# Direct loads of expert weights in chunks of 8192 bytes, ordered by DMA engine

**Profile.** How to read it: one execution, slowest core, us unless ns; L and a number is a source line. 1 busy time by engine, 2 the same in 40 slices (tenths; PEclk the granted TensorE clock), 3 DMA queues, 4 the chain that set the end, 5 groups by cost and what they waited for, 6 DMA issues and landing times.

```text
span 2471.3 us, 39891 instructions; the slowest of 8 cores (2436.6 to 2471.3 us)
## 1 busy us (share of the span) xinstructions
PE 2117.9 (86%) x12905; PEld 1205.6 (49%) x12905; DVE 941.5 (38%) x2004; ACT 977.2 (40%) x1949; POOL 548.2 (22%) x645
## 2 busy tenths in 40 slices
PE   3679799988898989989998989898998899887791
PEld 3545445644464547444554456444644464443340
DVE  7614242334224332434242422343243324342177
ACT  6614344344424442445344433444253434443000
POOL 0112222222222222222222222222222222221100
PEclk9889999999999999999999999999999999998896
DMA  9899999999999999999999999999989999999999
GB/s 283 191 186 174 182 165 180 180 181 170 180 181 172 182 171 181 173 183 174 183 159 179 183 182 177 165 173 184 179 158 183 169 176 177 183 166 232 246 269 341
DMA packets 107927, 466.63 MB, mean 189 GB/s; under 512 B 49744, under 2 KB 52432, under 8 KB 78160
## 3 DMA queue, kind: packets, MB, share of 16 engines
q0 software_dynamic: 92304, 386.20, 88.2%
q1 hardware_dynamic: 10256, 63.97, 7.9%
q10 hardware_dynamic: 5168, 13.92, 1.5%
HBM read 1371.56 MB, written 82.31 MB: 588 GB/s over the span
## 4 chain that ended last, share of the span: by engine, by line
PE 58%; DMA 24%; DVE 6%; ACT 5%; issue 4%; DVEq 2%; ACTq 1%; POOL 0%; SPq 0%; POOLq 0%
PE PM L582 20%; DMA ring<-wall 17%; PE PA L504 11%; PE PM L604 11%; PE PA L472 8%; DMA y4b<-y_scr 3%; DMA wend<-watt 2%; PE PM L561 1%; DVE resid L1133 1%; ACT sl L718 1%; PE PA L537 1%; PE PA L522 1%; PE PA L524 1%; ACT sl L716 1%; DVE gs L1099 1%
## 5 line engine op out<-in xcount | busy, mean ns | idle before, releaser
L582 PE MATMUL PM<-ring,xT 128*128 128x384 bf16 x4096 | 730.2, 333 | 67.8 <-DMA ring<-wall 57.5
L582 PEld LDWEIGHTS PM<-ring,xT 128*128 128x128 bf16 x4096 | 403.3, 100 | 354.9 <-issue 103.5
L604 PE MATMUL PM<-ring,hT 128*128 128x512 bf16 x1536 | 398.3, 414 | 61.8 <-DVE hT L1222 26.3
L1246 POOL DMA_INDIRECT ring<-wall,widx x192 | 196.8, 1025 | 782.2 <-PE PM L582 400.2
L504 PE MATMUL PA<-xnT,wring 128*128 128x512 bf16 x1536 | 347.5, 379 | 0.0
L716 ACT ACTIVATE sl<-gs 128x192 f32<-128x192 f32 x256 | 92.9, 363 | 594.0 <-DVE gs L1099 592.9
L604 PEld LDWEIGHTS PM<-ring,hT 128*128 128x128 bf16 x1536 | 156.7, 105 | 266.0 <-issue 130.4
L1099 DVE TENSOR_SCALAR gs<-PM 128x192 f32<-128x192 f32 x256 | 91.4, 357 | 438.3 <-PE PM L582 436.5
L1106 DVE TENSOR_TENSOR gs<-gs,sl 128x192 f32<-128x192 f32 x256 | 91.7, 358 | 417.4 <-ACT sl L720 417.4
L1240 POOL DMA_DIRECT2D ring<-wall x190 | 107.4, 565 | 617.7 <-PE PM L604 299.9
L472 PE MATMUL PA<-wring,xnT 128*128 128x256 bf16 x2048 | 237.3, 275 | 0.0
(11 more groups left out here) (145 smaller groups left out, 1942.4 us busy)
## 6 DMA issues: line engine op xcount, KB each, us to landing
ring<-wall POOLq DMA_DIRECT2D x190, 1536.0 KB, 19.3
y4b<-y_scr SPq DMA_DIRECT2D x15, 2048.0 KB, 19.5
wring<-watt POOLq DMA_DIRECT2D x56, 512.0 KB, 13.0
xstage<-x_tiles SPq DMA_DIRECT2D x16, 1024.0 KB, 19.5
resid<-x_tiles SPq DMA_DIRECT2D x1, 8192.0 KB, 52.6
out<-resid ACTq DMA_DIRECT2D x15, 512.0 KB, 16.6
xn_scr<-xn_tmp ACTq DMA_DIRECT2D x8, 512.0 KB, 26.6
wend<-watt POOLq DMA_DIRECT2D x8, 512.0 KB, 40.8
```

Of the source, the lines that this page charges most:

```text
L582: mm = tensor.matmul(out=PM[bank][:, 0:384], lhsT=xT[b % 2][:, k * P:(k + 1) * P], rhs=buf[:, k * 384:(k + 1) * 384], start=(k == 0), stop ...
L604: mm = tensor.matmul(out=PM[bank][:], lhsT=hT[:, j * P:(j + 1) * P], rhs=buf[:, j * 1024 + c * 512: j * 1024 + (c + 1) * 512], start=(j == ...
L1246: gpsimd.indirect_dma_start(out=ring[n % NR][:], out_offset=None, in_=wall_d[:], in_offset=bass.IndirectOffsetOnAxis(ap=widx[:, i * 33 + e ...
```

**Old kernel.**

| what | value |
|---|---|
| time, median of three | 2500.98 us |
| span of the profiled execution, slowest core | 2471.3 us |
| spans of the 8 cores | 2436.6 to 2471.3 us |
| TensorE matmuls busy | 2117.9 us (86%) |
| VectorE, ScalarE, GpSimd busy | 941.5, 977.2, 548.2 us |
| DMA packets, bytes | 107927, 466.63 MB |
| HBM read over the span | 1371.56 MB |
| direct loads of `ring` | 190, of 1536 KB written each |

**Reference program.**

```python
xn = layernorm(x)
# attention: 16 heads of 128, rotary embedding, RMS norm of q and k, causal softmax
# experts: 32 of them, the 4 best of each token
gate_up = einsum('td,edf->tef', xn, gate_up_proj)   # [32, 2048, 1536]
g, u = split(gate_up, 2)
next_states = einsum('tef,efd->ted', u * silu(g), down_proj)   # [32, 768, 2048]
x = x + attention(xn) + (next_states * router_weights).sum(experts)
```

**Modification.** The host makes a second copy of the expert weights, `wchk`. Its rows of 6144 values are cut in three chunks of 2048 (8192 bytes), and the chunks of the same place of sixteen rows lie beside each other. A direct load reads from this copy. Its outermost index `a`, of sixteen values, goes with partitions 8a to 8a + 7. What lands in `ring`, and where, is as before. The indirect loads, and the last two pieces of the last expert, still read `wall`.

```diff
+CHK = 2048
...
+    wchk_d = nc.dram_tensor("wchk", [NE * NPC, 8 * PW // CHK, 16, CHK], F32, kind="ExternalInput")
...
-            gpsimd.dma_start(out=ring[n % NR][:],
-                             in_=wall_d[n * P:(n + 1) * P, :].rearrange("(b a) f -> a b f", a=16)
-                             ).then_inc(r_in[n % NR], 16)
+            gpsimd.dma_start(out=ring[n % NR][:].rearrange("p (c f) -> p c f", f=CHK),
+                             in_=wchk_d[n].rearrange("s a f -> a s f")).then_inc(r_in[n % NR], 16)
...
-    return pieces.reshape(NE * NPC * P, PW)
+    chunks = np.concatenate([w, d], axis=1).reshape(NE * NPC, 16, 8, PW // CHK, CHK).transpose(0, 2, 3, 1, 4)
+    chunks = np.ascontiguousarray(chunks).reshape(NE * NPC, 8 * PW // CHK, 16, CHK)
+    return pieces.reshape(NE * NPC * P, PW), chunks
```

More of the change, by code:

```diff
@@ L1470, in make_in_maps @@
     gate = np.ascontiguousarray(gate)
-    wall = _expert_pieces(np.asarray(L0_ffn_gate_up_proj, dtype=np.float32),
-                          np.asarray(L0_ffn_down_proj, dtype=np.float32))
+    wall, wchk = _expert_pieces(np.asarray(L0_ffn_gate_up_proj, dtype=np.float32),
+                                np.asarray(L0_ffn_down_proj, dtype=np.float32))
     rtc, routec = _route_tables()
@@ L1480, in make_in_maps @@
         in_maps.append(dict(
-            x_tiles=np.ascontiguousarray(xs[blocks]), watt=watt, gate=gate, wall=wall, rtc=rtc, routec=routec,
+            x_tiles=np.ascontiguousarray(xs[blocks]), watt=watt, gate=gate, wall=wall, wchk=wchk, rtc=rtc, routec=routec,
             rope=rope[par], maskm=masks[par], constb=constb, fconst=fconst))
```

**Effect.** The kernel now needs 0.51% more time.

| | before | after |
|---|---|---|
| time, median of 22 executions each | 2498.15 us | 2511.07 us |
| ratio, with its 95% interval | | 1.0051 (1.0039 to 1.0062) |
| span of the profiled execution | 2471.3 us | 2509.2 us |
| spans of the 8 cores | 2436.6 to 2471.3 us | 2477.5 to 2509.2 us |

The kernel became slower by half a per cent, 12.9 us by the medians.

The account below looks back on a forecast made before the run. TensorE and the DMA engines were both held nearly full mid-kernel, with weight loads setting part of the pace. Winning back about half of 82.7 us of waits gave 2501 - 41 = 2460 us, range 2405 to 2540.

Parts of the forecast that it names:

- If denser reads relieve the memory, loads come sooner: Direct weight loads: engines reading one dense 128 KB stretch at a time would land loads sooner, winning back about 41 us.
- TensorE's 82.7 us of waits for direct loads: TensorE's waits at gate/up matmuls (57.5 us) and down matmuls (25.2 us); winning back all would give 2418 us.
- something shared held them back: Direct loads land in 10.9 us at best, 19.3 us in the median; other queues or the memory were said to delay them.
- the weights set part of the pace: The chain of waits runs through a load of the ring for 17% of the span; TensorE waits 82.7 us for direct loads.
- Runs of 8192 bytes are not dear in themselves: Attention weights, read in such runs, land a third of a direct load's bytes in 5.9 us at best.
- The way to the other side: Direct loads: 24 instead of 8 runs per engine cost 0.3 us more per load, 57 us, giving 2558 us; slower: chance 0.22.

**Why the prediction was wrong.**

**The main cause.** The dense order, the only thing in the change that was to make the loads faster, brought nothing that shows, and the sixteen further runs per engine in each load cost a little on a path that sets the kernel's pace. Whole rows of 24,576 bytes in a far order, in which by the program's indices the places of neighbouring engines lie 196,608 bytes apart instead of 24,576, took 0.9997 of the time before (0.9971 to 1.0024), so the order, as far as it was varied, does not matter here. Which engine reads which rows at a time no trace tells. Runs of 8192 bytes took 1.0051 times as long (1.0039 to 1.0062) in the dense order and 1.0038 times (1.0014 to 1.0062) in the far one; runs of 4096 bytes in the dense order took 1.0200 times (1.0137 to 1.0264). That the smaller runs are the cause is shown; why they cost is not. A fixed time for each run would have given about 1.013 for the 4096 bytes, just outside the interval.

**The step that failed:** "If denser reads relieve the memory, loads come sooner", with half of TensorE's 82.7 us of waits for direct loads won back. The prediction saw that direct loads land in 10.9 us at best and 19.3 us in the median, said that something shared held them back, and took the memory's order of addresses for something that could be relieved. A landing slower than the best case says nothing of the order; loads may as well queue behind one another and behind the other transfers. TensorE's waits for direct loads grew instead. With runs of 8192 bytes in place of whole rows, both in the far order and on one chip, they rose from 76.2 to 84.0 us in the mean of the cores, and the time by 9.5 us. With the change itself they rose from 75.8 to 96.1 us, but that profile comes from a slower chip or occasion. The forecast was 41 us faster, the result 12.9 us slower. That 2511 us lies inside the stated range of 2405 to 2540 us is the width of the range, not the mechanism.

**The bound was only half seen.** The prediction held TensorE and the DMA engines both nearly full, and said that the weights set part of the pace. With 12 of 16 gate/up matmuls and 4 of 6 down matmuls left out, TensorE was busy 534 us less and the time fell by 1.3%. So transfers, the direct loads above all, hold the kernel within 1.3% of its time even with much less to compute. How long it would take with all the matmuls and fewer loads was not tested. What limits the loads was not isolated. Two rates from the profile bear on it: 190 direct loads of 3.146 MB read and some 52 attention pieces of 1.049 MB in the 2160 us from the first to the last direct load of the kernel before make 302 GB/s read for weights alone, and the stretch from 800 to 1300 us moved 176 GB/s (bytes written) with all the matmuls and 177 GB/s without most of them. The Trainium skill, "HBM Reference", section "Specifications (TRN2)", gives about 358 GB/s as a core's share when both cores of a memory domain stream. The 302 GB/s, to which gathers and scatters come, lie below it, near enough that the bytes themselves may be the limit. No run here changed the bytes read, so this stays open.

**"Runs of 8192 bytes are not dear in themselves" was nearly right.** It was read from the attention weights' loads: they land in 5.9 us at best. The further runs cost 12.9 / 190 = 0.07 us per load in the whole kernel, and 23.0 / 190 = 0.12 us with most of the expert matmuls taken out; for each of the 16 further runs of an engine that is 4 to 8 ns. The Trainium skill, "DMA: Bandwidth & Descriptors", section "Bandwidth", puts the floor of a small transfer of 64 packets at about 10.5 ns for a packet. That is the time of one transfer, 0.67 us, divided by all its packets. Counted in the same way, over the 256 further runs of a load on all engines, the runs here cost 0.3 to 0.5 ns each, far below that floor. Yet zero was the wrong value for the cost once the gain against it was zero too.

**The way to the other side had the right cause and priced it four times too high.** The prediction named a fixed cost per run, at an estimated 0.3 us per load and 57 us in all, without saying from what; the whole kernel showed 0.07 us and 12.9 us. That the cost of a run is fixed is not shown. The packets' time in the profile would have misled in the same direction. On one chip, with the far order and runs of 8192 bytes in place of whole rows, it rose by 61 us per engine (2184 to 2246), and the time by only 9.5 us.

**The longer issue on GpSimd (0.56 to 0.78 us), which the prediction left out, is not the main cause.** In the kernel before, two small memsets ahead of every direct load made GpSimd wait 0.59 us more for the second alone, and the time was 1.0011 of before (0.9988 to 1.0034). In proportion to 0.22 us that leaves it at most a quarter of the loss, by estimate.

**What to carry to other kernels.**

Before reordering what DMA engines read, change the order alone with the size of the runs kept: here that moved the time by less than 0.3%, and the smaller runs that the dense order needed had their price in any order. To learn whether transfers or matmuls pace a kernel in which both look full, take most of the matmuls out and look at the time, not at the busy shares. The engines' packet time is no measure of either: its share passes 1, and a rise in it reaches the end only in part. Before holding two profiles against each other, check that each span fits the times of its own kernel. Here the two profiled executions lay 38 us apart and the medians 12.9 us, and the waits rose by 20.3 us from profile to profile, beside 7.8 us for the shorter runs on one chip.

**What the runs showed of the hardware.**

The granted clock of TensorE was lower where it was less busy, and that took part of a saving back. With the expert matmuls thinned out, TensorE was busy 336 instead of 457 us of the stretch from 800 to 1300 us, and the granted clock fell from 0.97 to 0.82. A gate/up matmul of the same shape then took 403 ns in the mean instead of 333. What that cost in time was not measured.

The cost of a run seems to have grown as runs became smaller. Going from 8 to 24 runs per engine and load cost 0.5%, and going to 48 cost 2.0%: 0.03% for each run in the first step, 0.06% in the second. The lower end of the second interval (1.0137 to 1.0264) would give 0.04%, so the growth is not certain, and a reason was not tested.

In most pairs of neighbouring cores one ends 15 to 35 us ahead of the other, in which order differs by execution: in the profiled execution of the kernel before, cores 0 and 1 took 2471.2 and 2456.0 us, cores 2 and 3 took 2461.7 and 2436.6 us, cores 4 and 5 took 2438.3 and 2471.3 us, and cores 6 and 7 took 2437.6 and 2470.6 us. The slower one sets the metric. No run tested why.
